# Where the condition units of two batch pairs are worked out, and when a mixture's routing is done, in a fused two-layer network

**Profiler page.** One profiled execution on the slowest core, in us unless ns is written; L12 is line 12 of the kernel. 1 busy time (PEld: TensorE's weight loads), 2 busy tenths in 40 slices (PEclk: granted clock), 3 DMA queues, 4 the chain that ended last, 5 costly groups with the idle time before them and its releaser, 6 DMA issues. The chain is left out here.

```text
span 1392.3 us, 14411 instructions
## 1 busy us (share of the span) xinstructions
PE 1173.3 (84%) x4614; PEld 622.2 (45%) x4614; DVE 833.4 (60%) x1222; ACT 592.0 (43%) x1732; POOL 488.3 (35%) x493
## 2 busy tenths in 40 slices
PE   0078899788995999999968989988898888987998
PEld 0033444334443444444435645543683437844443
DVE  7969996789964742363237849469641695414232
ACT  2144455444552322322227656468571676701110
POOL 2344767047671200010005728347550475400000
PEclk9999999999997999999989999989899998998999
DMA  6000000000034000000030000030000000000000
GB/s 262 0 0 1 1 1 0 1 0 1 0 125 163 0 0 0 1 1 0 34 151 1 1 1 1 1 143 1 1 1 0 1 0 1 2 8 1 0 0 30
DMA packets 5385, 32.74 MB, mean 24 GB/s; under 512 B 512, under 2 KB 1920, under 8 KB 3520
## 3 DMA queue, kind: packets, MB, share of 16 engines
q1 hardware_dynamic: 5312, 31.83, 5.8%
HBM read 30.78 MB, written 1.05 MB: 23 GB/s over the span
## 5 line engine op out<-in xcount | busy, mean ns | idle before, releaser
L789 POOL TENSOR_TENSOR decays<-decays,scores 128x768 f32<-128x768 f32 x64 | 121.9, 1907 | 146.7 <-ACT decays L723 146.3
L1381 POOL TENSOR_TENSOR prob_latent<-prob_latent,inverse_latent 128x128 f32<-128x128 f32 (+1 forms) x128 | 78.2, 636 | 192.1 <-DVE inverse_latent L1371 192.0
L554 PE MATMUL pg<-h,weights 128*128 128x512 f32 (+1 forms) x136 | 66.7, 614 | 71.2 <-PEq L323 68.6
L1974 POOL TENSOR_TENSOR f_pair<-m,weights 128x256 f32<-128x256 f32 x80 | 91.0, 1156 | 91.5 <-DVE m L1995 79.7
L1075 PE MATMUL ph<-h,weights 128*128 128x512 f32 x256 | 115.8, 597 | 0.0
L723 ACT ACTIVATE decays<-pcum,neg_cum 128x256 f32<-128x256 f32 (+1 forms) x256 | 86.5, 426 | 7.6 <-PE pcum L608 7.6
L554 PE MATMUL px<-h,weights 128*128 128x512 f32 x136 | 72.2, 656 | 20.7 <-DVE conv L861 20.7
L1221 DVE TENSOR_TENSOR mid<-up,ph 128x512 f32<-128x512 f32 x44 | 30.2, 686 | 98.9 <-ACT up L1132 98.9
L649 PE MATMUL pout<-g,weights 128*128 128x512 f32 x128 | 65.4, 635 | 24.9 <-DVE g L916 24.9
L1132 ACT ACTIVATE up<-ph 128x512 f32<-128x512 f32 x44 | 26.3, 597 | 141.0 <-PE ph L1075 141.0
L215 POOL TENSOR_TENSOR ev_pair<-euk,f_pair 128x1028 f32<-128x1028 f32 x8 | 24.3, 3034 | 173.4 <-DVE euk L262 173.4
(11 more groups left out here) (325 smaller groups left out, 2849.0 us busy)
## 6 DMA issues: line engine op xcount, KB each, us to landing
weights<-in_w_mixer SPq DMA_DIRECT2D x2, 2048.0 KB, 18.9
weights<-in_w_moe SPq DMA_DIRECT2D x2, 1536.0 KB, 7.9
moe_rest<-in_w_moe SPq DMA_DIRECT2D x2, 1536.0 KB, 13.4
weights<-in_w_gqa SPq DMA_DIRECT2D x1, 3072.0 KB, 9.6
weights<-in_w_gqa SPq DMA_DIRECT2D x1, 2048.0 KB, 14.2
weights<-in_w_moe SPq DMA_DIRECT2D x1, 1920.0 KB, 8.5
weights<-in_w_mixer SPq DMA_DIRECT2D x1, 1536.0 KB, 13.1
weights<-in_w_moe SPq DMA_DIRECT2D x1, 1152.0 KB, 13.0
```

Of the source, the lines that this page charges most:

```text
L554: op = nc.tensor.matmul(out[0:m, :], w[:, col + k * m:col + (k + 1) * m], net.h[:, ds(i * PAIR + k * TOK, TOK)], start=(k == 0), stop=(k = ...
L789: nc.gpsimd.tensor_tensor(decays[:, head % 4], decays[:, head % 4], scores[:], ALU.mult).then_inc(decay_scaled, 1)
L1381: op = nc.gpsimd.tensor_tensor(self.prob[:, slot, cols], self.prob[:, slot, cols], self.inverse[:, slot, t:t + 1].to_broadcast([P, P * (t ...
L1974: op = nc.gpsimd.tensor_tensor(out[:, :, s, :], src[:, :, 1 - s, :], sin[:, None, s, :].to_broadcast([P, 4, HALF]), ALU.mult)
```

**Timings so far.**

- time, median of 3 runs: 1392.07 us (1391.42 to 1392.83)
- profiled execution, its own time: 1394.49 us
- its span: 1392.3 us
- TensorE busy: 1173.3 us (84%)
- VectorE busy: 833.4 us (60%)
- ScalarE busy: 592.0 us (43%)
- GpSimd busy: 488.3 us (35%)
- mean granted TensorE clock: 0.962

**Computes.**

```python
def bi_wkv(r, k, v, w, u, time_emb):          # r = x, k = v = f
    tf = sigmoid(sum(time_emb, -1))[:, None, None]
    decay = exp(-exp(w))[None, :] * (0.5 + 0.5 * tf[:, :, 0])
    ek = exp(minimum(k, 30.0)); ekv = ek * v
    # nf, df: forward scans a = a * decay + (ekv, ek); nb, db: the same backward
    euk = exp(minimum(u + k, 30.0))
    num = nf + nb - ekv + euk * v
    den = df + db - ek + euk
    return sigmoid(r) * (num / maximum(den, 1e-08)) * (0.8 + 0.2 * tf)

x = x + mamba2_mixer(bi_wkv(x, f, f, w0, u0, t), ...)
x = x + moe_top4_of_16_and_shared(bi_wkv(x, f, f, w1, u1, t), ...)
x = x + latent_attention(bi_wkv(x, f, f, w2, u2, t), ...)
x = x + gqa_and_moe_top2_of_8(bi_wkv(x, f, f, w3, u3, t), ...)
```

**Patch.** The unit of a layer's second pair is worked out one stage later, beside the first pair of that layer's own stage. The order of the eight units (condition, pair) becomes: (0,0) in the opening stage; (0,1) and (1,0) in the mixer; (1,1), (2,0), (2,1), (3,0) in MoE0; (3,1) in the first pair of the latent attention. The steps per tile change in the mixer and in MoE0. `h` of the second pair is made inside the stage that uses it, and TensorE waits for `h` of each pair on its own. Each expert stage routes its first pair at the start and its second between the first pair's tiles.

```diff
         stages = [scan(net.den, net.e), own, scan(net.num, net.ev), ...]
+        if self.c == 0:
+            stages.insert(1, make_ev)          # ev = e * f_pair, a step for each k
...
# opening stage
-            for pair in range(PAIRS):
-                for step in unit.pool_numerator(pair):
-                    step()
+            for step in unit.pool_numerator(0):
+                step()
+            last = net.e[:, UNIT:2 * UNIT].rearrange("p (r t) -> p r t", t=SEG)
+            pool.wait_ge(e0_exp, 2)
+            pool.memset(last[:, :, 0:1], 0.0).then_inc(e_padded, 1)
...
             unit.scalar_operands(0, 0)
+            tanh_h(0)
             exp_e(1)
-            tanh_h()
-            unit.scalar_decay(1, 1)
-            unit.scalar_operands(1, 1)
...
+            steps = unit.vector(link, 0, 0)
+            take(steps, 4 * KT)
+            bound_e(1)
+            take(steps, len(steps))
+            make_h(0)
...
+COND_SHARES = ([0, 1, 2] + [1] * 13 + [3, 3, 2, 1], [0] + [1] * 15 + [2] * 4)
+COND_POOL = (9, 12, 15)
# mixer
+        units = [(CondUnit(net, 0, net.cond_sems), 1, 1), (CondUnit(net, 1, net.cond_sems), 0, 2)]
...
             for i in range(PAIRS):
+                pe.wait_ge(h_ready, i + 1)
                 gate_like(i, -1)
...
+                    if s == 2 and i == 0:
+                        tanh_h(1)
...
-                    if s in (5, 7, 9):
+                    if s in COND_POOL:
                         numerator.pop(0)()
...
-                    if s >= 2:
-                        take(cond, 2)
+                    take(cond, COND_SHARES[i][s])
                 assert not cond
+                if i == 0:
+                    make_h(1)
                 add_to_x(i, link)
...
# expert stages
+            units = {(0, 2): (1, 1, 3), (0, 12): (2, 0, 4), (1, 0): (2, 1, 5), (1, 9): (3, 0, 6)}
+        logit_at, turn_at, first_turn = (11, 14, S) if cfg.gate_product else (1, 5, 1)
...
+            logits(0)
             for i in range(PAIRS):
+                waiting = []
                 for m in range(N + 1):
                     if m < N:
                         up_project(i, m)
+                        if m >= S:
+                            waiting.append(m)
+                    if i == 0 and m == first_turn:
+                        turn_routes(0)
+                    if i > 0 or m >= first_turn:
+                        for each in waiting:
+                            spread_weight(i, each)
+                        waiting = []
                     if m >= 1:
                         down_project(i, m - 1)
+                    if i == 0 and m == logit_at:
+                        logits(1)
+                    if i == 0 and m == turn_at:
+                        turn_routes(1)
...
+                    if i == 0 and m == logit_at:
+                        read_logits(1)
+                    if (i, m) in ((0, 11), (1, 0), (1, 8)) and units:
+                        unit, pair, turn = units[i, m + (m > 0)]
+                        if (i, m) == (1, 8):
+                            act.wait_ge(down_done, N)
+                            act.wait_ge(x_added, 1)
+                            latent_tanh(0)
+                        unit.scalar_decay(pair, turn)
+                        unit.scalar_operands(pair, turn)
...
+            before_tile = {(0, S): (copy_routes, split_routes)}
+            read, choose, settle, copy_routes, split_routes = route_steps(1)
+            hooks = {(0, logit_at): [read], (0, logit_at + 1): [choose],
+                     (0, logit_at + 2): [settle], (0, turn_at): [copy_routes],
+                     (0, turn_at + 1): [split_routes]}
+            if make_h:
+                hooks[0, 10] = [lambda: make_h(1)]
+                hooks[1, 8] = [lambda: make_latent_h(0)]
...
-                    take(steps, 2)
+                    take(steps, 3 if m < 10 else 2)
+                    for step in hooks.get((i, m), ()):
+                        step()
...
# latent attention: tanh_h(1) and make_h(1) at its start, and
-                steps = unit.vector(link, i, i + 3 * PAIRS)
+                steps = unit.vector(link, 1, 7) if i == 0 else []
```

More of the change, by code:

```diff
@@ L284, in invert, with make_ev @@
                 link(op)
+        def make_ev(k):
+            here, both = columns(k)
+            v.wait_ge(self.f_scaled, turn + 1)
+            op = v.tensor_tensor(net.ev[:, both], net.e[:, both], net.f_pair[:, here], ALU.mult)
+            if k == KT - 1:
+                op.then_inc(self.ev_ready, 1)
         def factor():
@@ L320, in stage_condition @@
     unit = CondUnit(net, 0, net.cond_sems)
-    tanh_h, make_h, _ = condition_input(net, "_mixer")
+    net.mixer_input = condition_input(net, "_mixer")
+    tanh_h, make_h, _ = net.mixer_input
     with nc.Block() as block:
@@ L405, in _, with bound_e @@
             dve.wait_ge(pads_ready, 2)
-            for pair in range(PAIRS):
+            def bound_e(pair):
                 unit_cols = slice(pair * UNIT, (pair + 1) * UNIT)
@@ L410, in _ @@
                     .then_inc(min_ready, 1)
[L411 to L423, removed]
+            bound_e(0)
+            e = net.e[:, 0:UNIT].rearrange("p (r t) -> p r t", t=SEG)
+            dve.wait_ge(e0_exp, 1)
+            v.memset(e[:, :, 0:1], 0.0).then_inc(e_padded, 1)
+            dve.wait_ge(e_padded, 1)
+            steps = unit.vector(link, 0, 0)
[3 more added lines that the diff above has]
+            make_h(0)
 def condition_input(net, tag):
@@ L429, in condition_input, with scalar @@
     half_tanh, h_ready = net.sem(f"half_tanh{tag}"), net.sem(f"h_ready{tag}")
-    def scalar():
+    def scalar(*pairs):
         nc.scalar.wait_ge(net.x_loaded, 16)
-        for pair in range(PAIRS):
+        for pair in pairs or range(PAIRS):
             s = slice(pair * PAIR, (pair + 1) * PAIR)
@@ L523, in stage_mixer @@
         links = sem("mixer_links")
-        unit = CondUnit(net, 1, net.cond_sems)
+        units = [(CondUnit(net, 0, net.cond_sems), 1, 1), (CondUnit(net, 1, net.cond_sems), 0, 2)]
+        tanh_h, make_h, h_ready = net.mixer_input
         def conv_w(n, k):
@@ L734, in _ @@
             for i in range(PAIRS):
+                unit, unit_pair, turn = units[i]
                 begin_conv(i, 0)
@@ L758, in _ @@
                     if s == 0:
-                        unit.scalar_decay(i, i + PAIRS)
+                        unit.scalar_decay(unit_pair, turn)
                     if s == 1:
-                        unit.scalar_operands(i, i + PAIRS)
+                        unit.scalar_operands(unit_pair, turn)
+                    if s == 2 and i == 0:
+                        tanh_h(1)
                 nc.scalar.preload_act_table_set("natural_log_exp_and_others")
@@ L804, in _ @@
             for i in range(PAIRS):
-                numerator = list(unit.pool_numerator(i + PAIRS))
+                unit, _, turn = units[i]
+                numerator = list(unit.pool_numerator(turn))
                 for b in range(BB):
@@ L929, in _ @@
                 link = Links(dve, links, i, MIXER_LINKS)
-                cond = unit.vector(link, i, i + PAIRS)
+                unit, unit_pair, turn = units[i]
+                cond = unit.vector(link, unit_pair, turn)
                 taps(i, 0, link)
@@ L1029, in stage_moe, with weight_bank, logit_bank, turn_bank @@
         down_done, x_added = sem("down_done"), sem("x_added")
[L1030 to L1033, removed]
-        routed = N - S
+        zeroed, route_links = sem("zeroed"), sem("route_links")
+        units = {}
+        if cfg.gate_product:
+            units = {(0, 2): (1, 1, 3), (0, 12): (2, 0, 4), (1, 0): (2, 1, 5), (1, 9): (3, 0, 6)}
+            units = {at: (CondUnit(net, c, net.cond_sems), pair, turn)
+                     for at, (c, pair, turn) in units.items()}
+            net.latent_input = condition_input(net, "_latent")
+        tanh_h, make_h, h_ready = prepare or (None, None, None)
+        routed = N - S
+        T = BB * ST
+        logit_at, turn_at, first_turn = (11, 14, S) if cfg.gate_product else (1, 5, 1)
+        def weight_bank(m):
+            return pw[(m - S) % 2]
+        def logit_bank(i):
+            return pw[0] if i == 0 else weight_bank(logit_at + 1)
+        def turn_bank(i):
+            return pw[1] if i == 0 else weight_bank(turn_at + 1)
         block = mem.enter_context(nc.Block())
@@ L1051, in _, with logits, turn_routes @@
             pe.wait_ge(net.params_loaded, 16)
-            for n in range(TOK_TILES):
-                pair, at = n // (BB * ST), n % (BB * ST) * P
+            def logits(i):
                 if h_ready:
[L1055 to L1066, removed]
+                    pe.wait_ge(h_ready, i + 1)
+                out = logit_bank(i)
+                for n in range(T):
+                    for k in range(KT):
+                        op = nc.tensor.matmul(out[:, n * E:(n + 1) * E],
+                                              net.h[:, i * PAIR + k * TOK + n * P:][:, 0:P],
```

(184 more changed lines are left out.)

14 lines of the change are left out of this document (5 added, 9 removed).

**After the run.** Run time went down by 3.0%.

The changed kernel takes 1350.77 us (median of 4 runs, 1349.78 to 1352.36) against 1392.45 us for the kernel before, measured beside it: 41.7 us less, a ratio of 0.9702 with a 95% interval of 0.9685 to 0.9719. The time lies 4.8 us above the forecast of 1346 and inside the range.

What follows compares the result with a forecast made beforehand. The prediction took TensorE, 84% busy, to bound the kernel, so its idle time counts. Its terms, -29 - 18 - 3 + 12 - 4 - 4 = -46, gave 1346 us, range 1333 to 1364.

Steps and rivals of the forecast that it cites:

- Opening, -29: Opening stage: TensorE starts near 39.4 us instead of 68.62, not waiting for the second pair's condition; -29 us.
- Mixer, -18: Mixer: one condition step per tile instead of two brings back about two thirds of 28 us of TensorE idling; -18 us.
- MoE0's routing, -3: First expert stage: one pair's routing starts 1.2 us earlier, hides behind two tiles, then waits some 3 for split weights; -3 us.
- Four units in MoE0, +12: First expert stage: holds four condition units instead of two, at first three steps per tile, charged 3 us each; +12 us.
- Latent attention, -4: Latent stage: half of h is ready at once and one condition unit less is worked there; -4 us.
- MoE1, -4: Last expert stage: the routing is hidden likewise, as in the first expert stage; -4 us.
- The rival: MoE0: VectorE has no room, four units of 29 us lengthen it one for one, about 1450 us; slower given 0.03.

**Why the prediction was right where it was, and where it missed.**

The main cause: the kernel is 41.7 us faster because one of the two condition units that TensorE had to wait for at the start is now worked beside the mixer's tiles, and because the units' steps in the mixer stand one to a tile instead of two. With that unit put back into the opening, all else kept, the kernel takes 1366.3 us instead of 1350.8; with two steps per tile put back into the mixer it takes 1365.8. Each is worth about 15 us, 30.6 together. The last stage with both pairs routed first costs another 3.6. Effects of single edits need not add up, and the rest of the 41.7 us, some 7, no run took apart. Two further units moved, one from the mixer and one from the latent attention, into the first expert stage, and work is cheaper there: its four units cost 13.1 us, 3.3 each, and one unit in the mixer's first pair 12.2.

- *Opening, -29.* Right: TensorE's first matmul went from 68.62 to 38.47 us. But this is not what the move earns. The forecast put the unit's cost in its new place into one term for the whole mixer, so it never priced the move by itself: the unit costs the mixer's first pair 12.2 us (175.5 with it, 163.3 without), and with it in the opening the kernel takes 15.6 us more, not 29.
- *Mixer, -18.* Nearly right, -15.9, and for the reason given: VectorE is as busy as before, and TensorE idles 1.03 of 35 us where it idled 6.65. That one step per tile would mostly fit beside the tile's own vector work, scans apart, was right as well: a tile of 8.35 us takes 8.4 to 8.5 beside a step that is no scan, and 8.96 beside a scan. What comes on top is at the pair's ends: 2.7 us ahead of the first output projection, and 5.4 us where the steps left for the last tiles stand, with the second pair's `h` behind them.
- *MoE0's routing, -3.* This step failed; the gain there is 0.6 us. Hiding the routing behind two tiles, with a wait for the split weights of some 3 us behind them (3.9), did gain 2.7 us up to the fourth tile, which starts 26.5 us after the stage's first matmul instead of 29.2. What the sum left out is the second pair: its logits and transposes, done ahead of all tiles before, now stand among them and take 2.1 us. With no unit in the stage its first pair takes 144.7 us, and it took 145.35 before, routed ahead and with a unit that cost nothing visible. The clock took a part of the gain as well: the 16 matmuls moved ahead of the routing run right behind an idle wait of 7.2 us, at a granted clock of 0.54, and take 9.98 us; behind the routing they took 8.10, and at full clock they take 7.03.
- *Four units in MoE0, +12.* The size was right: without them the stage takes 276.0 us instead of 289.1. The reason was not. I charged VectorE's own work and bursts on ScalarE. With the units' three GpSimd operations cut to 4 columns the stage takes 280.3 us, so 8.8 of the 13.1 come from GpSimd's part: while it runs, three of VectorE's short routing operations take 2.3 to 2.5 us each instead of 0.2 to 0.4, and TensorE waits 3.2 us for the second pair's routing instead of 1.2. The forecast's own row showed this hold and was read past it: the two scans of 4.05 us in the kernel before stood beside a GpSimd operation, and two such scans take 2.34 us alone. The sum also took +12 as all new, though two units had stood in that stage before. The trace bears that out: at two steps per tile those two, with the same GpSimd operations, cost TensorE nothing visible (it waits 1.2 and 0.9 us in the two pairs for the product that VectorE makes ahead of each down projection, 0.9 and 0.9 with no unit). No run has the four units at two steps per tile, so how much of the cost is the third step stays open.
- *Latent attention, -4.* Too small: the stage is 6.3 us shorter in the traces, and its first matmul comes 0.5 us after the last sum into `x` of MoE0, where it came 2.8 us after it. Those 2.4 us stand in MoE0's line of the stage times; without them MoE0 grew by 12.4. No run took the stage's one remaining unit or its early `h` apart.
- *MoE1, -4.* Borne out by the runs' times: with both pairs routed first in this stage the kernel takes 3.6 us more. The stage is only 1.7 us shorter in the trace, but the clock at its start blurs a single trace by some 2 us.

The rival, that VectorE has no room in MoE0 and the kernel ends near 1450 us, fell: the stage grew by 10 us, not 116. The sum came within 4.8 us partly by luck. With the 2.4 us counted to the latent attention, the traces put MoE0 at +12.4 against a forecast of +9 and the mixer at 2.1 us less gain than forecast, while the latent attention gained 8.7 us instead of 4.

**What to carry to other kernels.**

Price a move of work off a serial stretch by two terms, what leaves it and what the work costs in its new place, and measure the second by leaving the place empty: here 29 us left and 12 came back. Work that fills an in-order engine's spare time should go into each tile in the smallest share that gets it done; in the mixer, two steps per tile instead of one cost 15 us for the same work. A routing that moves from ahead of the tiles to among them is not gone: count its own matmuls where they land. Where TensorE waits for short operations of VectorE, keep GpSimd operations of some 2.4 us, like those here, away from them.

**What the runs showed of the hardware.**

Two short VectorE operations that started up to 0.3 us behind a GpSimd operation ended only when that one had, within 0.2 us: a 128x64 tensor-tensor took 2.27 us instead of 0.23, a 16x512 copy 2.33 instead of 0.28, beside GpSimd operations of 2.35 and 2.41 us. The Trainium skill, page "SBUF — State Buffer", section "Who interferes with whom", states that a VectorE instruction with two SBUF inputs contends with a GpSimd instruction that reads SBUF, and that copies in the two-port modes do so as well, the later one waiting for the whole of the earlier. The traces agree: both kinds are seen, and with GpSimd's operands cut to 4 columns both operations are short again.

Scans are lengthened too. In the changed kernel two scans in MoE0 took 4.46 us beside a GpSimd operation:

```profile
420.89 4.46 DVE L246 TENSOR_TENSOR_SCAN num<-decay,ev 128x514 f32<-128x514 f32 x2
421.06 3.21 POOL L215 TENSOR_TENSOR ev_pair<-euk,f_pair 128x1028 f32<-128x1028 f32 x1 [34.55 <-DVE euk L262]
```

and with the small GpSimd operation the same two took 2.34:

```profile
422.96 2.34 DVE L247 TENSOR_TENSOR_SCAN num<-decay,ev 128x514 f32<-128x514 f32 x2
423.13 1.05 POOL L216 TENSOR_TENSOR ev_pair<-euk,f_pair 128x4 f32<-128x4 f32 x1 [34.61 <-DVE euk L263]
```

Here GpSimd is held as well: 4 columns took 1.05 us behind a scan and 0.20 elsewhere.

The kernel before has the same, in a row that the forecast took for two scans alone. Two scans by themselves, then two beside a GpSimd operation:

```profile
469.02 2.34 DVE L246 TENSOR_TENSOR_SCAN num_b<-decay,ev 128x514 f32<-128x514 f32 x2
...
473.89 2.36 POOL L225 TENSOR_TENSOR num<-num,ev_pair 128x1028 f32<-128x1028 f32 x1
474.39 4.05 DVE L246 TENSOR_TENSOR_SCAN den_b<-decay,e 128x514 f32<-128x514 f32 x2
```

Work moved ahead of a wait can be slow itself. Behind 7.2 us of idle time TensorE was granted 0.54 of its clock, near the lower of its two levels (1.2 and 2.4 GHz), for the first 10 us, and the 16 matmuls meant to cover the routing took 42% longer (9.98 against 7.03 us). In the kernel before, behind the routing wait of 5.53 us, the same 16 took 8.10 us.
